# Two fields of the first cross layer as one product with a table of category rows times the weights, a changed order of the first chunks, and three pairs of split buffers instead of two

**Profile.** One profiled execution on the slowest core, in us unless ns is written; L12 is line 12 of the kernel. 1 busy time (PEld: TensorE's weight loads), 2 busy tenths in 40 slices (PEclk: granted clock), 3 DMA queues, 4 the chain that ended last, 5 costly groups with the idle time before them and its releaser, 6 DMA issues.

```text
span 629.2 us, 6580 instructions
## 1 busy us (share of the span) xinstructions
PE 556.2 (88%) x2433; PEld 380.4 (60%) x2433; DVE 327.7 (52%) x747; ACT 139.9 (22%) x171; POOL 203.1 (32%) x219
## 2 busy tenths in 40 slices
PE   3577845999989999799999977789999999999997
PEld 2345534455545555365545555568888888888885
DVE  2338584258575545745565566654453636353134
ACT  2121211000101111021103354543131313222214
POOL 6777777777777766700000000000000000000011
PEclk9966875999998999989999999999999999999998
DMA  4951211677884767645567377744424242322100
GB/s 101 353 187 51 55 49 52 212 221 221 269 264 144 239 201 229 217 143 165 174 180 255 121 239 209 234 125 126 114 75 127 62 126 64 112 65 87 50 1 0
DMA packets 59548, 93.06 MB, mean 148 GB/s; under 512 B 8158, under 2 KB 38943, under 8 KB 59517
## 3 DMA queue, kind: packets, MB, share of 16 engines
q1 hardware_dynamic: 52989, 79.26, 40.1%
q0 software_dynamic: 6528, 13.38, 7.8%
HBM read 92.62 MB, written 0.00 MB: 147 GB/s over the span
## 4 chain that ended last, share of the span: by engine, by line
PE 71%; DVE 11%; POOL 8%; issue 4%; ACT 4%; DMA 1%; POOLq 0%; SPq 0%; DVEq 0%; ACTq 0%
PE pA L1245 21%; PE pA L1330 8%; PE pA L1331 8%; PE pA L1332 8%; POOL seq L530 8%; PE pH L1148 5%; PE pT L1130 3%; PE pM L1162 3%; DVE k_split L760 2%; ACT k_split L627 2%; DVE hist L811 2%; PE pT L1372 2%; PE pA L1255 2%; PE pT L1373 2%; PE pT L1374 2%
## 5 line engine op out<-in xcount | busy, mean ns | idle before, releaser
L530 POOL DMA_INDIRECT seq<-in_L_rec_item_table,idx x200 | 193.8, 969 | 65.9 <-issue 59.8
L1245 PE MATMUL pA<-k_slot,x0T 128*128 128x512 f32 (+1 forms) x360 | 156.1, 582 | 0.0
L540 POOL TENSOR_TENSOR spread<-spread,minus_half 128x1 f32<-128x1 f32 x8 | 4.4, 550 | 350.6 <-DVE spread L1070 350.6
L1245 PEld LDWEIGHTS pA<-k_slot,x0T 128*128 128x128 f32 x360 | 67.4, 195 | 68.9 <-issue 61.2
L1330 PE MATMUL pA<-x,w_hi 128*128 128x512 f32 x225 | 87.8, 390 | 0.8 <-DVE x0b L905 0.8
L1332 PE MATMUL pA<-x,w_lo 128*128 128x512 f32 x225 | 87.6, 389 | 0.0
L1331 PE MATMUL pA<-x,w_hi 128*128 128x512 f32 x225 | 87.6, 389 | 0.0
L639 ACT CAST w_hi<-w_raw 128x1920 fp32r<-128x1920 f32 (+1 forms) x20 | 34.5, 1727 | 127.6 <-PE pA L1332 108.2
L811 DVE SCALAR_TENSOR_TENSOR hist<-seq,exps,hist 128x128 f32<-128x128 f32 x200 | 54.6, 345 | 0.7
L760 DVE TENSOR_TENSOR w_lo<-w_raw,w_hi 128x1920 fp32r<-128x1920 f32 (+1 forms) x20 | 41.0, 2052 | 20.5 <-ACT w_hi L639 20.5
L945 DVE SCALAR_TENSOR_TENSOR xf<-pA,vec,x0T 128x512 f32<-128x512 f32 x15 | 11.3, 751 | 77.4 <-PE pA L1332 77.4
(11 more groups left out here) (177 smaller groups left out, 644.2 us busy)
## 6 DMA issues: line engine op xcount, KB each, us to landing
k_slot<-in_L_rec_cross_K SPq DMA_DIRECT2D x60, 512.0 KB, 4.6
k_slot<-in_L_rec_cross_K SPq DMA_DIRECT2D x60, 448.0 KB, 4.1
w_raw<-in_L_rec_cross_K SPq DMA_DIRECT2D x15, 960.0 KB, 5.6
w_raw<-in_L_rec_w SPq DMA_DIRECT2D x5, 768.0 KB, 4.4
seq<-in_L_rec_item_table,idx POOLq DMA_INDIRECT x200, 3.4
w<-in_L_rec_w SPq DMA_DIRECT2D x1, 512.0 KB
emb<-in_r_item_emb_d SPq DMA_DIRECT2D x1, 256.0 KB, 2.8
bil_w<-in_L_rec_bil_W SPq DMA_DIRECT2D x1, 256.0 KB
```

The lines of the kernel that those rows point to most:

```text
L530: nc.gpsimd.indirect_dma_start(seq[n % RING][:, q, :], None, table, bass.IndirectOffsetOnAxis(ap=idx[:, t, s0 + q:s0 + q + 1], axis=0))\
L1245: ins = mm(accs[j], x0T[:, t, k, :], slots[slot_of(u)][:, j * BANK:j * BANK + acc_width(2 * h + j)], start=False, stop=(k == KT - 1))
```

**Starting point.**

- time, median of 3 (lowest to highest): 632.63 us (630.25 to 636.02)
- the profiled execution: its own time, its span: 631.01 us, 629.2 us
- PE (TensorE) busy: 556.2 us, 88%
- DVE (VectorE) busy: 327.7 us, 52%
- ACT (ScalarE) busy: 139.9 us, 22%
- POOL (GpSimd) busy: 203.1 us, 32%
- granted TensorE clock, mean: 0.944
- moved by DMA: 93.06 MB, 148 GB/s

**Computes.**

```python
like_feat = cate_table[likes_level]            # (512, 128), 11 different rows
view_feat = cate_table[views_level]
target = item_id_feat + item_img_feat
seq_emb = item_table[item_seq]                 # (512, 50, 128)
x = concatenate([t, seq_emb, t - seq_emb, t * seq_emb])
scores = relu(x @ aw1 + ab1) @ aw2 + ab2       # masked where item_seq == 0
hist_feat = einsum('bs,bsd->bd', softmax(scores), seq_emb)
sparse = stack([like_feat, view_feat, item_id_feat, item_img_feat, hist_feat])
w = sigmoid(relu(mean(sparse, -1) @ se_w1 + se_b1) @ se_w2 + se_b2)
se = sparse * w[:, :, None]
vids = einsum('bfd,fde->bfe', se[:, :4], bil_W)
bil = stack([vids[:, i] * se[:, j] for i in range(4) for j in range(i + 1, 5)])
dnn_in = concatenate([se, bil])                # (512, 1920)
xc = dnn_in
for i in range(2):                             # the two cross layers
    xc = dnn_in * (xc @ cross_K[i] + cross_bias[i]) + xc
h = gelu(ln(xc @ w1 + b1)); h = gelu(ln(h @ w2 + b2)); return sigmoid(h @ w3 + b3)
```

**Change tried.** The products of fields 0 and 1 with K0 (blocks k = 0 and 1) are no longer made per tile. Once, after chunk 4, `table_half` multiplies the 11 category rows with these two blocks of K0 and puts the bias (plus one) beside them, 23 rows that stand at three places (for high and low parts) of a 128-row `table` in fp32r; ScalarE and VectorE split it. Each half of each tile then starts with one fp32r product of `lev_t` (the one-hot levels times their gates) and `table`, in the place of the product that only added the bias. So a tile has 26 units instead of 30 (`KU` = 13 for each half): 78 native ones, 65 of them with chunks 5 to 19, and 26 split ones.

Chunks 0 to 4 run in another order: on TensorE `chunk_scores(n)` stands ahead of `chunk_turn(n + 1)`, and on VectorE `chunk_product(n + 1)` stands behind `chunk_rows(n)`. The products `vids_rows` of tiles 1 to 3 move from behind chunk 3 into chunks 5 to 7. Four of the multiplications of `x0_rows` go from VectorE to ScalarE (`x0_fields`). The split buffers are three pairs instead of two, over the memory of six slots; the first block of cross layer 1 is loaded into the buffer `x0b[0]`.

The core of the diff:

```diff
     HALF_N = (2 * BANK, TD - 2 * BANK)
-    UNITS = 2 * NT * KT
+    KU = KT - 2
+    UNITS = 2 * NT * KU
     SLOTS = 12
     SLOT = 2 * BANK
-    SPLIT = UNITS - 2 * KT
+    SPLIT = UNITS - 2 * KU
     RAWS = 6
-    assert SPLIT % SLOTS == 6
+    PAIRS = 3
+    TABLE = 8
+    assert SPLIT % SLOTS == 6 and RAWS == 6
     FIRST = CPT
-    PER = 5
-    POST = PER * (NC - FIRST)
-    assert POST % KT == 0
+    POST = KU * (NC - FIRST) // 3
+    assert (NC - FIRST) % 3 == 0
+    def units_at(n):
+        u = KU * ((n - FIRST) // 3)
+        return (range(u, u + 4), range(u + 5, u + 8), range(u + 9, u + KU))[(n - FIRST) % 3]
+    def unit_between(n):
+        return None if (n - FIRST) % 3 == 2 else units_at(n).stop
     def round_at(n):
...
-            return u % SLOTS if u < SPLIT else SLOTS - RAWS + (u - SPLIT) % RAWS
+            return u % SLOTS if u < SPLIT else SLOTS - RAWS + (u - SPLIT + RAWS - 2) % RAWS
+        def native_done(s):
+            return max(u for u in range(SPLIT) if slot_of(u) == s) + 1
         def loads_of(u):
-            return sum(slot_of(i) == slot_of(u) for i in range(u + 1))
+            return sum(slot_of(i) == slot_of(u) for i in range(u + 1)) + (slot_of(u) >= TABLE)
         def k_hi(u):
-            return k_split[(u - SPLIT) % 2 * 2]
+            return k_split[(u - SPLIT) % PAIRS * 2]
         def k_lo(u):
-            return k_split[(u - SPLIT) % 2 * 2 + 1]
+            return k_split[(u - SPLIT) % PAIRS * 2 + 1]
...
+        def raw_of(n):
+            return w_raw[n % 2] if n else x0b[0]
...
+        MARK = 2 * LV
+        def marks(x):
+            return x.rearrange("p (r c) -> p r c", r=P // LOW)[:, 0:3, :]
+        def table_acc(h, j):
+            w = acc_width(2 * h + j)
+            return (pA, pH)[h][:, j * BANK:j * BANK + w]
...
+            late(b0_row[:, :], a['L0_rec_cross_bias'][0:1, :])
+            late(iota_row[:, :], iota_in.rearrange("l a -> a l").broadcast_to([P, LV]))
+            for j, name in enumerate(('r_likes_level', 'r_views_level')):
+                sp.dma_start(levels_p[:, j, :], a[name].rearrange("(t p) -> p t", p=P),
+                             allow_slow_non_contiguous=True).then_inc(s_late, 16)
+                LATE.append(1)
...
+            for h in range(2):
+                for k in range(2):
+                    s = TABLE + 2 * h + k
+                    sp.dma_start(slots[s][:, 0:HALF_N[h]],
+                                 K_ROWS[0, k, :, h * SLOT:h * SLOT + HALF_N[h]]).then_inc(s_kr[s], 16)
             for u in range(UNITS):
-                h, k = u // KT % 2, u % KT
+                h, k = u // KU % 2, 2 + u % KU
                 if u >= SPLIT + RAWS:
                     sp.wait_ge(s_kl, u - RAWS - SPLIT + 1)
+                elif u >= SPLIT:
+                    sp.wait_ge(s_un, native_done(slot_of(u)))
                 elif u >= SLOTS:
                     sp.wait_ge(s_un, u - SLOTS + 1)
+                elif u >= TABLE:
+                    sp.wait_ge(s_tab, (u - TABLE) // 2 + 1)
                 sp.dma_start(slots[slot_of(u)][:, 0:HALF_N[h]],
                              K_ROWS[0, k, :, h * SLOT:h * SLOT + HALF_N[h]]).then_inc(s_kr[slot_of(u)], 16)
             for m in range(KT):
                 if m == 0:
-                    sp.wait_ge(s_un, SPLIT)
+                    sp.wait_ge(s_x1l, 12)
                 elif m == 1:
                     sp.wait_ge(s_kl, UNITS - SPLIT)
                 else:
                     sp.wait_ge(s_wl, m - 1)
-                sp.dma_start(w_raw[m % 2][:, 0:TILE].rearrange("p (k n) -> p k n", k=KT),
+                if m == 2:
+                    sp.wait_ge(s_un, UNITS)
+                sp.dma_start(raw_of(m)[:, 0:TILE].rearrange("p (k n) -> p k n", k=KT),
                              K[1, :, :, m * P:(m + 1) * P]).then_inc(s_raw[m % 2], 16)
...
-                nc.scalar.copy(vids_of(t), pA[:, (t + 1) % 2 * BANK:((t + 1) % 2 + 1) * BANK]
+                nc.scalar.copy(vids_of(t), (pM[:, :] if t else pA[:, BANK:2 * BANK])
...
+            def table_hi(h):
+                act.wait_ge(s_tab, h + 1)
+                nc.scalar.copy(table[:, h * SLOT:h * SLOT + HALF_N[h]],
+                               (pA, pH)[h][:, 0:HALF_N[h]]).then_inc(s_tbh, 1)
+            def x0_fields(t):
+                act.wait_ge(s_gf, t + 1)
+                for j in range(2):
+                    nc.scalar.activation(marks(lev_b[:, t % 2, :])[:, :, j * LV:(j + 1) * LV], one_hot_b[:, t, j, :, :],
+                                         ACT.Copy, scale=gate[:, j:j + 1])
+                for f in range(NV):
+                    ins = nc.scalar.activation(part(x0b[t % 2], f), fields_of(t)[:, f, :], ACT.Copy,
+                                               scale=gate[:, f:f + 1])
+                ins.then_inc(s_x0f, 1)
             def x0_out(t):
                 act.wait_ge(s_x0t, t + 1)
+                nc.scalar.copy(lev_t[:, t, :], pM[:, 3 * P:4 * P]).then_inc(s_lvh, 1)
                 nc.scalar.copy(x0T[:, t, 0:12, :], pT[:, :].rearrange("p (k n) -> p k n", n=P)).then_inc(s_x0a, 1)
...
-                w = HALF_N[u // KT % 2]
+                w = HALF_N[u // KU % 2]
                 act.wait_ge(s_kr[slot_of(u)], 16 * loads_of(u))
-                if u < SPLIT + 2:
-                    act.wait_ge(s_un, SPLIT - SLOTS + 7 + 2 * (u - SPLIT))
+                if u < SPLIT + PAIRS:
+                    act.wait_ge(s_un, native_done(2 * (u - SPLIT)))
                 else:
-                    act.wait_ge(s_un, u - 1)
+                    act.wait_ge(s_un, u - PAIRS + 1)
                 nc.scalar.copy(k_hi(u)[:, 0:w], slots[slot_of(u)][:, 0:w]).then_inc(s_kh, 1)
             def split_w(n, width=TILE):
                 j = n % 2
                 act.wait_ge(s_raw[j], 16 * (n // 2 + 1))
+                raw = raw_of(n)
...
+            table_hi(0)
+            tile_gates(0)
+            x0_fields(0)
+            table_hi(1)
+            x0_out(0)
+            chunk_copy(FIRST)
+            for n in range(FIRST, NC):
+                if x0_at(n) is not None:
+                    x0_fields(x0_at(n))
+                if n - FIRST + 1 < NT:
+                    vids_rows(n - FIRST + 1)
+                if round_at(n) is not None:
+                    x1_hi(round_at(n))
+                if x0_at(n) is not None:
+                    x0_out(x0_at(n))
+                if n + 1 < NC:
+                    chunk_copy(n + 1)
+                chunk_exp(n)
                 if n % CPT == CPT - 1:
                     tile_gates(n // CPT)
-                if n == FIRST - 1:
-                    x0_out(0)
-                    chunk_copy(n + 1)
+            x0_fields(NT - 1)
             x0_out(NT - 1)
...
             split_k(SPLIT)
+            split_k(SPLIT + 1)
             for i in range(6, 8):
-                u = i * KT
-                split_k(u + 1)
+                u = i * KU
                 split_k(u + 2)
                 x1_hi(2 * i - 2)
                 split_k(u + 3)
                 split_k(u + 4)
                 x1_hi(2 * i - 1)
-                for m in range(u + 5, min(u + KT + 1, UNITS)):
+                for m in range(u + 5, min(u + KU + 2, UNITS)):
...
+            dve.wait_ge(s_late, 16 * len(LATE))
+            v.done(nc.vector.memset(mark[:, :], 0.0))
...
+            v.done(nc.vector.tensor_scalar(b0_row[:, :], b0_row[:, :], 1.0, None, ALU.add))
+            v.done(nc.vector.memset(marks(mark[:, :])[:, :, MARK:MARK + 1], 1.0))
+            for j in range(2):
+                v.done(nc.vector.tensor_copy(marks(cate_cols[:, j, :])[:, :, j * LV:(j + 1) * LV],
+                                             vec[:, NR:NR + LV].unsqueeze(1).broadcast_to([P, 3, LV])))
+            CATE_COLS = v.n
...
                 dve.wait_ge(s_gr, t + 1)
-                v.done(nc.vector.tensor_scalar(gate[:, :], gate[:, :], 0.5, 0.5, ALU.mult, ALU.add))
-                v.wait()
+                nc.vector.tensor_scalar(gate[:, :], gate[:, :], 0.5, 0.5, ALU.mult, ALU.add).then_inc(s_gf, 1)
+                dve.wait_ge(s_gf, t + 1)
                 v.done(nc.vector.tensor_scalar(part(x, NV), hist[:, t % 2, 0, :], gate[:, NV:NF], None, ALU.mult))
-                for f in range(NV):
-                    v.done(nc.vector.tensor_scalar(part(x, f), fields[:, f, :], gate[:, f:f + 1], None, ALU.mult))
                 for i in range(NV):
...
-                v.wait(4 + 6)
+                v.wait(6)
...
+                dve.wait_ge(s_lvh, t + 1)
+                nc.vector.tensor_copy(x0T[:, t, 12:KT, :], pM[:, 0:(KT - 12) * P].rearrange("p (k n) -> p k n", n=P))
+                low = lev_t[2 * LOW:3 * LOW, t, :]
+                lo_part(low, pM[2 * LOW:3 * LOW, 3 * P:4 * P], f32(low)).then_inc(s_x0v, 1)
+            def table_lo(h):
+                dve.wait_ge(s_tbh, h + 1)
+                part_of = table[:, h * SLOT:h * SLOT + HALF_N[h]]
+                nc.vector.scalar_tensor_tensor(
```

(190 more changed lines are left out.)

66 lines of the change are left out of this document (22 added, 44 removed).

**Effect.** Faster: a run takes 3.5% less time than it did.

The changed kernel takes 610.58 us (median of 4, 609.22 to 611.16) against 632.3 us before in the same runs; the ratio is 0.9647, 95% interval 0.9599 to 0.9695. It is faster, by 21.7 us of the 31 that were forecast. The profiled execution took 609.22 us, its span is 607.4 us, and its mean granted clock 0.917, against 0.944 before. Each ratio is that of a kernel to the kernel before, run beside it; one run of the kernel before in the first four experiments, 635.47 us, was in a slower state and is left out of their ratios, so these need not be the quotients of the medians.

A forecast was written before the change was run, and what follows sets the result against it. TensorE was taken to bound the kernel nearly everywhere from about 105 us, except in the split units, paced by turns of ScalarE, VectorE and TensorE. The sum 632.6 - 17 - 17 + 1 gave about 600 us; predicted 601, range 591 to 614.

The forecast's parts named there:

- 17 us net from the native units: Native stretch: six units of each kind go, 19.6 us, less about 4.5 us, plus about 2 us back from VectorE.
- 17 us from the split units: Split stretch: 8 us from four fewer units and 10 us from three pairs, together taken as 17 us.
- a loss of 1 us in the opening: Opening: less overlap between chunks, partly paid back by a clock that is up sooner; net loss 1 us.
- 26 units at 1.6 instead of 2.06 us: Split units with three pairs: a pace of 1.6 us a unit, giving another 10 us on 26.
- the 8 us of the four dropped units: Split units: four fewer at 2.06 us each give 8 us.
- loads might hold the splits back: Split units: loads of the blocks may hold back the faster pace; the two gains together were taken as 17 us.
- The price of a unit: Split units cost 2.06 us each; native units 1.74 us, or 1.53 us in the narrow half.
- the 4.5 us set against it: Native stretch: products of the tiles' second order, moved from the idle opening into the busy stretch, cost about 4.5 us.
- The step that failed: Native stretch: TensorE bounds it at full clock, so twelve fewer units save 19.6 us, 17 us net.
- a gain of 2 us from less work of VectorE: Tile ends: less of VectorE's work there gives back about 2 us.
- the table's 12 products would fall beside VectorE's work: Opening: the table's twelve products fall beside VectorE's tile end.
- delay the turn of chunk 5 by 0 to 5 us: Opening: less overlap between chunks makes the transposes at 104.37 us begin 0 to 5 us later.

The follow-up runs named there:

- the first four experiments: Changed kernel with, separately: five units of cover at tile ends, 601.66 us; two split pairs, 614.48; earlier cross layer 1 load, 608.19; old order of chunks 0-4, 616.16.

**Why the prediction was right in its direction and its range, and too large in two terms.**

The prediction put the gain in three terms: 17 us net from the native units, 17 us from the split units, a loss of 1 us in the opening, together 600 us. The kernel took 610.6 us against 632.3, inside the range of 591 to 614 and 10 us over the sum. The 17 us of the split units were themselves loosely added up: 26 units at 1.6 instead of 2.06 us are 12 us and not the 10 it has; with the 8 us of the four dropped units that is 20, where 17 were taken, as loads might hold the splits back.

**The main cause of the gain is the work taken off TensorE.** TensorE bounds the kernel from about 104 us on, and the table takes 12 native and 4 split units out. With two pairs of split buffers and the old order of the first chunks put back, so that the table and some small moves are left of the change, the kernel took 615.2 us against 631.8 before, ratio 0.9764 (0.9689 to 0.9839), which is 15 to 17 of the 22 us. No run takes out the table and keeps the rest; the small moves (four multiplications on ScalarE, some products moved out of the opening) weren't tried by themselves. The price of a unit was right. Four split units fewer at 2.06 us are 8.2, and with two pairs put back the split stretch went from 63.7 to 55.5 us. Twelve native ones fewer at 1.53 to 1.74 us are 19.6, and where the clock held up, in the run with five units instead of four ahead of each tile end's turn, the native stretch (from the first native unit to the first split half) went from 244.3 to 223.3 us. The products of the other tiles, moved into it from the opening, took three times 1.1 us, not the 4.5 us set against it.

**The step that failed: that fewer units shorten a stretch bounded by TensorE by their whole length.** The native stretch went from 244.3 to 236.9 us, a gain of 7.5 and not of 17. The prediction took TensorE as busy at full clock throughout from a row of 200 to 260 us, which lies between two tile ends; for the tile ends it put down a gain of 2 us from less work of VectorE, and nothing for a longer wait or for the clock. The 10 units taken out beside chunks 5 to 19 were also cover. At a tile's end VectorE finishes the softmax sum, the gates and the 15 blocks of columns, and TensorE can only turn them when that is done; until then it lives on native units. The kernel before had five there, the changed one four. TensorE's last transposes ahead of the first of these ends, VectorE's chain and the turn, in the changed kernel's chain of waits (start, length, what; L1361 is the turn):

```profile
166.69 1.16 PE pT L1253 x10
...
169.92 2.78 DVE hist L910 x10
...
177.32 1.54 DVE x0b L974 x6
178.85 1.06 DVE x0b L979 x4
...
180.01 2.82 PE pT L1361 x12
```

and the same turn in the kernel before:

```profile
188.62 1.53 PE pT L1211 x12
```

The chain from 167.86 us, where the transposes end, to the turn is 12.2 us, and no shorter for having fewer units beside it (it was 12.5 before; moving four multiplications to ScalarE had shortened it a little). TensorE's busy time and clock (the first number behind the length, and the third from the end) around it:

```profile
175.00:180.00 5.00, 1.16 (x10) 0.35 (x6) 4.69 (x21) 1.91 (x7) 4.01 (x4) 0.88 0.72 246
180.00:185.00 5.00, 3.67 (x16) 3.27 (x17) 1.76 (x4) 1.27 (x2) 3.78 (x5) 0.50 0.14 39
185.00:190.00 5.00, 4.97 (x22) 4.90 (x23) 1.07 (x2) 0.77 (x2) 3.78 (x5) 0.50 0.21 52
190.00:200.00 10.00, 10.00 (x29) 4.23 (x30) 5.54 (x18) 1.00 (x2) 7.56 (x9) 0.88 0.61 180
```

TensorE is idle 5.2 us between 175 and 185 (3.9 ahead of the turn, the rest behind it), and from the end of the wait on the granted clock is 0.50, that is 1.2 GHz, for over 10 us: the turn's 12 transposes take 2.82 us instead of the 1.53 of the kernel before. In the kernel before the same end had 3.2 us of idle time (2.5 ahead of the turn), and only the ten microseconds behind it had a mean of 0.83:

```profile
185.00:190.00 5.00, 2.50 (x17) 1.64 (x16) 4.33 (x16) 0.00 (x0) 3.79 (x4) 1.00 0.80 273
190.00:200.00 10.00, 9.26 (x37) 5.36 (x36) 6.29 (x18) 2.88 (x3) 7.55 (x8) 0.83 0.25 67
```

With two levels, 1.2 and 2.4 GHz, a mean of 0.83 over 40 us is 13.6 us at the lower one, which costs at most 6.8 us of work at full clock (less, as TensorE is idle for part of it); the changed kernel has that at both of its tile ends between 160 and 280 us, where the kernel before, with 0.96 and 0.91, lost at most 1.6 and 3.6 us. Its idle time in the two stretches is 10.8 us against 7.9. Moving units so that five stand ahead of each turn, with none taken away or added, gave a mean clock of 0.96 in both stretches (at most 1.6 us each), cut the wait ahead of the first turn from 3.9 to 1.9 us and that ahead of the second only from 3.6 to 3.4, and took 601.7 us instead of 610.6. Its four runs (601.2 to 603.3 us) all lie under the four of the changed kernel (609.2 to 611.2), and the intervals of the two ratios to the kernel before (0.9463 to 0.9564, and 0.9599 to 0.9695) don't meet: this cover is worth about 9 us here. That the time comes near the forecast sum of 600 us is partly luck, as the native units then gave 21.0 us in the trace, more than 17, and the split units are still short of theirs. Of the 13.5 us by which the native stretch shrank, the clock is at most 10 (two times 6.8 less 1.6), the waits ahead of the two turns about 2, and 1.7 are the seven units behind chunk 19, which took 10.52 us instead of 12.22.

The cover isn't all that decides the clock. With four units ahead of each turn, and only a load at the end of the split units put earlier, one trace (of a run of 602.9 us, where the kernel's other four took 607.9 to 610.9) had the usual wait of 3.6 us ahead of each of the two turns; the transposes of the first took 2.82 us, those of the second 1.50, and the clock of the two stretches was 0.91 and 0.96. Its native stretch took 230.7 us, 6.2 less than the 236.9 of the changed kernel with the same units; three other kernels with four units took 236.4, 236.7 and 236.8, each with 0.83 in both stretches. So the clock alone was worth 6.2 us between these traces, where the count by means (13.6 less 5.2 us) gives 8.4. What spared that one trace the long stretch at half clock isn't shown, and how surely a fifth unit spares a kernel the long stretch at half clock rests on one trace and the times of four runs.

The trace agrees here with the Trainium skill, "TensorE: Matmul & The Clock Gate", section "What's actually happening", which has it that "the default state is throttled, and activity releases the throttle": the stretches 120 to 160 and 200 to 240 us, in which TensorE is busy for 39.6 and 40.0 us, stand at 1.00.

**The opening, forecast at a loss of 1 us, was a gain of 4 us in the profiled execution, and is not settled.** The first native unit began at 103.8 us in that trace, at 107.9 in the one of the kernel before. The prediction held that the table's 12 products would fall beside VectorE's work and that the more serial order would delay the turn of chunk 5 by 0 to 5 us. The products were not beside it but in the path: they took 12.9 us in that trace and reached right up to the turn of tile 0. But the first native unit began at 103.8, 107.1, 107.8 and 112.0 us in four traces of kernels that are the same up to there, with the table's products at 12.9, 16.1, 12.9 and 16.6 us, as the clock stood, and the turn of chunk 5 at 102.0, 105.3, 106.0 and 110.2, against 104.4 before. Two kernels with the old order had the first unit at 111.5 and 107.8 us, inside that spread, and took 5.6 and 0.7 us longer than their partners. So neither the sign nor the size of this term is shown.

**The split units, forecast at 17 us, gave 11.8 us, of which the third pair is only a small part.** 8.2 us of that are the four units fewer, and 3.7 the third pair, which was forecast at 10. The mechanism was right in the middle of a half: with two pairs one turn of ScalarE, VectorE and TensorE, 4.1 us, serves two units, and with three it serves three, as ScalarE's high parts in the middle of the half show (the timeline of ScalarE; start, length, what):

```profile
355.49 1.06 ACT L704 CAST k_split<-k_slot 128x1024 fp32r<-128x1024 f32 x1 [0.30 <-PE pA L1407]
356.85 1.05 ACT L704 CAST k_split<-k_slot 128x1024 fp32r<-128x1024 f32 x1 [0.30 <-PE pA L1407]
358.27 1.05 ACT L704 CAST k_split<-k_slot 128x1024 fp32r<-128x1024 f32 x1 [0.36 <-PE pA L1407]
...
363.81 0.94 ACT L704 CAST k_split<-k_slot 128x896 fp32r<-128x896 f32 x1 [0.44 <-PE pA L1407]
370.66 0.59 ACT L688 CAST x<-pM 128x512 fp32r<-128x512 f32 x1 [5.91 <-PE pM L1373]
371.14 1.78 ACT L704 CAST k_split<-k_slot 128x896 fp32r<-128x896 f32 x2
```

One begins every 1.36 to 1.42 us, against 2.06 before, and less than the 1.6 us that were taken as the pace. The missed part is at the start of a half and at the end of the split units. ScalarE has the high part of turned rows (L688) ahead of its next splits in its program, and waits for TensorE to turn them: no split runs from 364.8 to 371.1 us, though the buffers for the next one came free at 368.0, when the first unit of the half was done. And the faster splits overtook a load: the load of the first block of cross layer 1 is issued only when 20 of 26 low parts are made. That left it enough time when a unit took 2 us, and not now: it landed at 387.8 us, while the last split was done at 386.5, and block 0 began at half clock. With this load put earlier, the stretch and what follows became 4.2 us shorter in the trace (49.4 and 213.2 us against 51.9 and 214.9), though the median, 608.2 us, moved by less than the runs scatter. With two pairs put back, the kernel took 614.5 us, 3.9 us more; of the 5.1 us by which its traced span is longer, 3.3 lie in the opening, which is the same program, and 2.0 in the split units and what follows. That ScalarE's order is what holds up the splits at the start of a half was read from the trace; it wasn't tried.

The Trainium skill's "PSUM — Partial Sum Buffer", section "Engine vs sequencer instructions", calls the queues of ScalarE and VectorE strictly first in, first out; the gap of 5.91 us ahead of L688 in this timeline agrees.

**What to carry to other kernels.**

Work of TensorE that fills the wait for another engine is cover, and taking it out is worth its length only where nothing is waited for; after a cut, count again what stands between the start of the other engine's chain and the point that waits for it, and move units there from places that have no wait. A lost unit of cover can cost several times its 1.7 us, as the clock can stay at half behind the gap: the same 65 units, dealt out anew, were worth 9 us. Read the clock of more than one trace before pricing that, since one with the same gaps was spared a dip. When a stage gets faster, look at the transfers that were started by its progress: a load of 8.6 us that had six units of 2.06 us to land in now has six of 1.24.

**What the runs showed of the hardware.**

How far the half clock reaches behind a gap isn't told by the length of the gap alone. In the kernel before, TensorE waited 2.5 and 3.9 us ahead of two turns, and both ran at full clock (1.53 and 1.56 us for 12 transposes), with the half clock coming behind them. In the changed kernel it waited 3.9 and 3.6 us, the turns ran at half clock (2.82 and 2.79 us), and at the first of them the half clock stayed for over 10 us, though TensorE was busy 4.97 of 5 us in part of it, with transposes and short products. With the load put earlier it waited 3.6 us twice, and the turns took 2.82 and 1.50 us. Of the five profiled kernels with four units of cover, four have a clock of 0.83 in both stretches (160 to 200 and 240 to 280 us) and the one with the early load 0.91 and 0.96; the one with five units has 0.96 twice.

The same opening took 103.8 to 112.0 us in four traces. The mean clock of a whole execution says little about its time: in the five runs of the kernel with the early load it ran from 0.926 at 610.9 us to 0.962 at 602.9, but with five units of cover the run with the highest (0.959) was the slowest of four (603.3 us), and of the changed kernel's four runs the one with the lowest (0.917) was the fastest (609.2 us).
